# Layer 0 of a two-layer graph network: two tiles of each narrow round fetched by TensorE instead of gathered by GpSimd

**Profiler page.** One profiled execution on the slowest core, in us unless ns is written; L12 is line 12 of the kernel. 1 busy time (PEld: TensorE's weight loads), 2 busy tenths in 40 slices (PEclk: granted clock), 3 DMA queues, 4 the chain that ended last, 5 costly groups with the idle time before them and its releaser, 6 DMA issues.

```text
span 3740.1 us, 66826 instructions
## 1 busy us (share of the span) xinstructions
PE 2391.9 (64%) x16640; PEld 1945.6 (52%) x16641; DVE 2445.8 (65%) x6241; ACT 1277.0 (34%) x3881; POOL 2789.7 (75%) x2950
## 2 busy tenths in 40 slices
PE   5433343444344444444444898989988898999887
PEld 3333333333333333334334677777777777777775
DVE  7444444444466666566665777777777778888886
ACT  4433343434455555555553111111111121111222
POOL 7777777777777777777774777777777777777776
PEclk7555555555555555555556999999999999999997
DMA  4222222222222222222223444344434343444443
GB/s 99 43 42 42 41 44 42 43 42 43 42 44 44 43 43 43 45 42 45 43 45 93 92 92 93 89 96 95 96 91 95 91 96 91 96 95 99 92 95 69
DMA packets 351566, 254.21 MB, mean 68 GB/s; under 512 B 254112, under 2 KB 279153, under 8 KB 351322
## 3 DMA queue, kind: packets, MB, share of 16 engines
q0 software_dynamic: 94016, 146.16, 19.1%
q1 hardware_dynamic: 242688, 99.68, 11.5%
q10 hardware_dynamic: 14618, 6.14, 0.6%
HBM read 244.43 MB, written 7.25 MB: 67 GB/s over the span
## 4 chain that ended last, share of the span: by engine, by line
POOL 60%; issue 24%; PE 6%; DVE 3%; ACT 3%; DMA 1%; ACTq 1%; DVEq 0%; POOLq 0%; SPq 0%
POOL rows L687 60%; PE bank L1071 4%; ACT onehot L739 1%; PE bank L1058 1%; DMA rows<-table,src_i 1%; DMA src_i<-in_src_dram 0%; ACT L781 0%; DVE score L1342 0%; ACTq L732 0%; ACT pair L759 0%; PE bank L953 0%; DVE hot L1485 0%; PE bank L986 0%; PE pair L954 0%; PE bank L1084 0%
## 5 line engine op out<-in xcount | busy, mean ns | idle before, releaser
L687 POOL DMA_INDIRECT rows<-table,src_i x2850 | 2697.3, 946 | 905.3 <-issue 863.4
L1071 PE MATMUL bank<-node,hot 128*128 128x288 bf16 x9310 | 1230.9, 295 | 28.8 <-issue 15.4
L986 PE MATMUL bank<-onehot,rows 128*97 128x72 f32 (+1 forms) x3048 | 584.9, 369 | 808.7 <-ACT onehot L769 808.7
L1071 PEld LDWEIGHTS bank<-node,hot 128*128 128x128 bf16 x9310 | 932.5, 101 | 285.0 <-issue 18.0
L986 PEld LDWEIGHTS bank<-onehot,rows 128*97 128x97 f32 x3048 | 530.8, 281 | 848.2 <-issue 785.6
L1485 DVE TENSOR_SCALAR hot<-node,key 128x642 bf16<-128x642 int16 x1862 | 870.2, 538 | 125.5 <-PE bank L1071 75.4
L891 ACT ACTIVATE pair<-dst_i 128x8 f32<-128x8 int32 x196 | 35.2, 180 | 1175.5 <-DVE rows L1511 926.3
L739 ACT ACTIVATE onehot<-iota,far_dst 128x72 f32 (+1 forms) x1564 | 384.3, 328 | 23.4 <-ACT far_dst L736 0.7
L1320 DVE SCALAR_TENSOR_TENSOR other<-onehot,bank 128x576 f32<-128x576 f32 (+1 forms) x196 | 121.8, 621 | 408.3 <-ACT bank L752 337.2
L1058 PE MATMUL bank<-onehot,rows 128*96 128x40 f32 (+1 forms) x3128 | 308.5, 257 | 102.2 <-DVE acc L1521 52.5
L1058 PEld LDWEIGHTS bank<-onehot,rows 128*96 128x96 f32 x3128 | 297.2, 170 | 124.5 <-issue 102.3
(11 more groups left out here) (202 smaller groups left out, 1921.5 us busy)
## 6 DMA issues: line engine op xcount, KB each, us to landing
attr<-in_edge_attr_dram SPq DMA_DIRECT2D x190, 336.0 KB
rows<-table,src_i POOLq DMA_INDIRECT x2850
node<-in_src_dram SPq DMA_DIRECT2D x195, 64.0 KB
attr<-in_edge_attr_dram SPq DMA_DIRECT2D x190, 48.0 KB
dst_i<-in_dst_dram SPq DMA_DIRECT2D x200, 4.0 KB
src_i<-in_src_dram SPq DMA_DIRECT2D x195, 4.0 KB
src_i<-in_src_dram SPq DMA_DIRECT2D x190, 3.5 KB
dst_i<-in_dst_dram SPq DMA_DIRECT2D x190, 3.5 KB
```

The costliest lines, as they stand in the source:

```text
L687: pool.indirect_dma_start(rows[:, u, j * width:(j + 1) * width], None, table, bass.IndirectOffsetOnAxis(ap=src_i[:, u, j:j + 1], axis=0))\
L986: last = pe.matmul(total[:, 0:w], rows0(u, it)[:, j, 0:D1], wide(weights, w)[:, j, :], start=j == 0, stop=j == most - 1)
L1071: last = pe.matmul(p_got[t], hot[:, c % HOTS, i, t * P:(t + 1) * P], tab[:, a, :, :].rearrange("p k d -> p (k d)"), start=a == 0, stop=a = ...
```

**Timings so far.**

| | before |
|---|---|
| median of 3 runs | 3740.75 us |
| the profiled execution's own time | 3741.97 us |
| its span | 3740.1 us |
| GpSimd busy | 2789.7 us (75%) |
| VectorE busy | 2445.8 us (65%) |
| TensorE matmul busy | 2391.9 us (64%) |
| ScalarE busy | 1277.0 us (34%) |
| chain that ended last | GpSimd gathers 60%, issue 24%, TensorE 6% |
| granted TensorE clock, mean | 0.705 |

**Reference program.**

```python
# layer 0
h = x @ W;  src, dst = edges + self-loops
e = leaky_relu((h @ att_src)[src] + (h @ att_dst)[dst], 0.2)
e = exp(e - segment_max(e, dst)[dst])
alpha = e / (segment_sum(e, dst)[dst] + 1e-16)
x = layernorm(x + tanh(segment_sum(h[src] * alpha[:, None], dst) + bias))
# layer 1
h = gelu(x @ W_pre + b_pre)
aggr = segment_sum(h[src] * edge_attr, dst)
z = x + aggr
y = gelu(gelu(z @ W1 + b1) @ W2 + b2)
out = layernorm(x + z + y)
```

**Change tried.** In rounds 4 to 18 of layer 0 the last tile of the first two groups of a round is fetched by TensorE. During rounds 1 and 2, in nine steps, x with its score column is split into three bf16 parts, kept in buffers that layer 0 does not use otherwise (the edge features' buffer, the tail of x1, part of the one-hot buffer). Each group then carries two of the ten pieces of the fetch for the next round: about 5 blocks each, 49 in a round, with one comparison of 256 indices on VectorE and two matmuls of 294 columns on TensorE for each block. Two banks of the accumulator memory are freed for it, by which the two products of the middle stage share one bank, and the first chunks of the middle stage are held until round 3. Between the layers, the sync engine issues the loads of the fetched tiles' indices after the stores of the table instead of ahead of them.

```diff
+BOOKED0 = 2
+FROM0 = 4
+ERA0 = 10
...
+        flat = [attr[:, :, :].rearrange("p s n -> p (s n)").bitcast(BF16),
+                x1[:, NB:NP // P, :].rearrange("p a d -> p (a d)").bitcast(BF16),
+                hot[:, :, :, :].rearrange("p s i e -> p (s i e)")]
+        ROOM = SLOTS * TILES * D * 2 // (3 * D2), (NP // P - NB) * 2 // 3
+        HOT_B = NB - sum(ROOM)
+        PART0 = 5
...
+        TABLE0 = [(b, e, flat[0], 0) for b, e in shares(0, ROOM[0], 4)] + \
+            [(ROOM[0], ROOM[0] + ROOM[1], flat[1], ROOM[0])] + \
+            [(b, e, flat[2], sum(ROOM)) for b, e in shares(sum(ROOM), HOT_B, 3)]
+        PIECE0 = [NB * c // ERA0 for c in range(ERA0 + 1)]
...
+        def table0_left(k):
+            n = TABLE0[k][1] - TABLE0[k][0]
+            return rowu[:, :, :].rearrange("p r e -> p (r e)")[:, 0:n * D2].rearrange("p (a d) -> p a d", d=D2)
+
+        hot0 = flat[2][:, HOT_B * 3 * D2:HOT_B * 3 * D2 + HOTS * PART0 * BOOKED0 * P]\
+            .rearrange("p (s i e) -> p s i e", s=HOTS, i=PART0)
...
-        p_top, p_topb, p_newp = bank[0][0:WIN, 0:P], bank[1][:, 0:WIN], bank[1][:, P:P + WIN]
+        p_top, p_topb, p_newp = bank[0][0:WIN, 0:P], bank[0][:, P:P + WIN], bank[0][:, P + WIN:P + 2 * WIN]
...
-        p_node, p_node2 = bank[6], bank[7]
+        p_node, p_node2 = bank[6], bank[6]
+        p_got0 = [bank[i][:, 0:3 * D2] for i in (1, 7)]
...
+        def booked0(it, u, w):
+
+            return u < BOOKED0 and in_era(it, w)
...
+        def era_at(it, u):
+
+            return it + 2 if u == SLOTS - 1 else it + 1
+
+        def pieces_at(u):
+
+            return (0, 1) if u == SLOTS - 1 else (2 * u + 2, 2 * u + 3)
+
+        def piece_no(it, u, c):
+
+            return (it + (2 if u == SLOTS - 1 else 1)) * ERA0 + c - FROM0 * ERA0
...
+        SPLIT_AT = ((1, 0), (1, 1), (1, 2), (1, 3), (1, 4), (2, 1), (2, 2), (2, 3), (2, 4))
...
+                    if not attrs and booked0(it, u, ws[0]):
+                        load_split(g, u, e)
+                        return
...
+            def load_src0(it):
+
+                if not first_era(it, SLOTS - 1):
+                    sp.wait_ge(q_src16, it + 2)
+                for k in range(BOOKED0):
+                    sp.dma_start(src_all0[:, k * P:(k + 1) * P],
+                                 src[src_rows(it + 2, k)].rearrange("(p e) -> p e", p=1).broadcast_to([P, P]))\
+                        .then_inc(q_src, 16)
...
-                if u == 0 and it is not ROUNDS:
+                if u == 0 and it is not ROUNDS and not first(it):
                     load_booked_src(it)
                 if first(it) and u == SLOTS - 2:
-                    sp.wait_ge(m_g, MCHUNKS + 1)
+                    sp.wait_ge(m_g, MCHUNKS + 2)
                     store_half(table1, m_st)
-                    sp.wait_ge(m_g, MCHUNKS + 2)
+                    sp.wait_ge(m_g, MCHUNKS + 3)
                     store_end(table1, m_st)
+                    load_booked_src(it)
...
-                    for j in range(TILES - (e is e1 and booked(it, u))):
+                    for j in range(TILES - (booked(it, u) if e is e1 else booked0(it, u, ws[0]))):
...
+            def split0(k):
+                if k > 0:
+                    act.wait_ge(h_rest, k)
+                    act.activation(table0_part(k - 1)[:, :, 1, :], table0_left(k - 1), ACT.Copy).then_inc(h_mid, 1)
+                if k < len(TABLE0):
+                    if TABLE0[k][2] is flat[2]:
+                        act.wait_ge(e0.free, 2 * SLOTS + SLOTS)
+                    act.activation(table0_part(k)[:, :, 0, :], table0_rows(k), ACT.Copy).then_inc(h_hi, 1)
+
+            def shorten_src0(it):
+
+                act.wait_ge(q_src, 16 * BOOKED0 * (it + 3 - FROM0))
+                if not first_era(it, SLOTS - 1):
+                    act.wait_ge(q_hot, (it + 2 - FROM0) * ERA0)
+                act.activation(src16_0, src_all0, ACT.Copy).then_inc(q_src16, 1)
...
+                if split_step(it, u) is not None:
+                    split0(split_step(it, u))
+                if u == SLOTS - 1 and in_era(era_at(it, u), w):
+                    shorten_src0(it)
...
+            def fetch0(it, u, c):
+
+                pe.wait_ge(q_hot, piece_no(it, u, c) + 1)
+                if c == 0:
+                    if first_era(it, u):
+                        pe.wait_ge(h_tab, len(TABLE0))
+                    else:
+                        pe.wait_ge(q_out, it + 2 - FROM0)
+                for i, a in enumerate(range(PIECE0[c], PIECE0[c + 1])):
+                    for t in range(BOOKED0):
+                        last = pe.matmul(p_got0[t], hot0[:, c % HOTS, i, t * P:(t + 1) * P], table0_block(a),
+                                         start=a == 0, stop=a == NB - 1)
+                last.then_inc(q_done, 1)
...
+                if in_era(era_at(it, u), w):
+                    for c in pieces_at(u):
+                        fetch0(it, u, c)
...
             def middle(c, blocks=MB):
                 pe.wait_ge(m_col, c + 1)
+                pe.wait_ge(m_g, c + 1)
...
-                v.memset(ready_n[:, 0:1], 0.0)
+                v.memset(ready_n[:, 0:HELD + 1], 0.0)
                 v.memset(ready_n[:, ROUNDS + 1:ROUNDS + 2], float(MCHUNKS))
                 v.wait_ge(s_v, 7)
-                v.tensor_reduce(ready_n[:, 1:ROUNDS + 1], ready[:, :, :], AX.X, ALU.add).then_inc(s_v, 1)
+                v.tensor_reduce(ready_n[:, HELD + 1:ROUNDS + 1], ready[:, HELD:, :], AX.X, ALU.add).then_inc(s_v, 1)
...
+            def split_rest0(k):
+
+                if k > 0:
+                    v.wait_ge(h_mid, k)
+                    v.tensor_tensor(table0_part(k - 1)[:, :, 2, :], table0_left(k - 1), table0_part(k - 1)[:, :, 1, :],
+                                    ALU.subtract).then_inc(h_tab, 1)
+                if k < len(TABLE0):
+                    v.wait_ge(h_hi, k + 1)
+                    if k > 0:
+                        v.wait_ge(h_tab, k)
+                    v.tensor_tensor(table0_left(k), table0_rows(k), table0_part(k)[:, :, 0, :], ALU.subtract)\
+                        .then_inc(h_rest, 1)
+
+            def taken0(it):
+
+                v.wait_ge(q_done, (it + 2 - FROM0) * ERA0)
+                for k in range(BOOKED0):
+                    last = v.tensor_reduce(rows0(k, it + 1)[:, TILES - 1, :], p_got0[k].rearrange("p (k d) -> p d k", k=3),
+                                           AX.X, ALU.add)
+                last.then_inc(q_out, 1)
+
+            def marks0(it, u, c):
+
+                if c == 0:
+                    v.wait_ge(q_src16, it + 3)
+                if not first_era(it, u) or c >= HOTS:
+                    v.wait_ge(q_done, piece_no(it, u, c) - HOTS + 1)
+                for i, a in enumerate(range(PIECE0[c], PIECE0[c + 1])):
+                    last = v.tensor_scalar(hot0[:, c % HOTS, i, :], src16_0, key[:, a:a + 1], None, ALU.is_equal)
+                last.then_inc(q_hot, 1)
...
+                    if split_step(it, u) is not None:
+                        split_rest0(split_step(it, u))
+                    if u == SLOTS - 1 and in_era(it + 1, ws[0]):
+                        taken0(it)
+                    if in_era(era_at(it, u), w):
+                        for c in pieces_at(u):
+                            marks0(it, u, c)
...
-            prev = groups(v, attend, middle_due, alone=2)
+            prev = groups(v, attend, middle_due, alone=FROM0, apart=1)
...
```

More of the change, by code:

```diff
@@ L214, in gnn, with shares, table0_part, table0_block @@
         got = node[:, at_got:at_got + BOOKED * D].rearrange("p (u d) -> p u d", d=D)
+        flat = [attr[:, :, :].rearrange("p s n -> p (s n)").bitcast(BF16),
[4 more added lines that the diff above has]
+        PART0 = 5
+        assert HOTS * PART0 * BOOKED0 * P + HOT_B * 3 * D2 <= HOTS * PART * HC
+        def shares(a, n, parts):
+            cuts = [a + n * i // parts for i in range(parts + 1)]
+            return list(zip(cuts, cuts[1:]))
+        TABLE0 = [(b, e, flat[0], 0) for b, e in shares(0, ROOM[0], 4)] + \
+            [(ROOM[0], ROOM[0] + ROOM[1], flat[1], ROOM[0])] + \
+            [(b, e, flat[2], sum(ROOM)) for b, e in shares(sum(ROOM), HOT_B, 3)]
+        PIECE0 = [NB * c // ERA0 for c in range(ERA0 + 1)]
+        assert max(b - a for a, b in zip(PIECE0, PIECE0[1:])) <= PART0 and ERA0 == 2 * SLOTS
+        assert all((e - b) * D2 <= RING * CB * D for b, e, _, _ in TABLE0)
+        def table0_part(k):
+            a, b, t, base = TABLE0[k]
+            return t[:, (a - base) * 3 * D2:(b - base) * 3 * D2].rearrange("p (a k d) -> p a k d", k=3, d=D2)
+        def table0_block(a):
+            k = next(k for k, (b, e, _, _) in enumerate(TABLE0) if b <= a < e)
+            return table0_part(k)[:, a - TABLE0[k][0], :, :].rearrange("p k d -> p (k d)")
+        def table0_rows(k):
+            a, b = TABLE0[k][0:2]
+            return x1[:, a:b, :]
+        def table0_left(k):
[3 more added lines that the diff above has]
```

(115 more changed lines are left out.)

**Forecast.** GpSimd's gathers were taken to bound layer 0's narrow rounds, a group's share falling from 10.0 to 9.5 us. Saving 37.5 us less 15 us taken back gave 22.5 us gained: 3718 us, range 3694 to 3775.

**Effect.** New time over old: 1.0129, so slower.

The changed kernel takes 3788.35 us (median of 6 runs, 3784.4 to 3795.25) against 3740.91 us of the kernel before in the same session: a ratio of 1.0129 (95% interval 1.0116 to 1.0142), 47 us slower, and above the top of the predicted range. The profiled execution took 3793.43 us, its span is 3791.5 us.

The account below looks back on a forecast made before the run.

Parts of the forecast that it names:

- the step that failed: Narrow rounds of layer 0: the fetch lengthens TensorE's unbroken work, so its clock rises above 0.50 most of the time.
- 9 us for stretches at half clock: Narrow rounds of layer 0: 9 us taken back from the gain where TensorE's clock would not rise.
- the gathers' 37.5 us: GpSimd, rounds 4 to 18 of layer 0: 30 gathers removed at 1.25 us each save 37.5 us.
- 6 for rounds with a chunk of the middle stage: Layer 0: 6 us taken back for three middle-stage chunks, whose rounds lose their slack.
- 0.78 with 63% busy: Clock evidence: TensorE's clock was 0.78 in a stretch 63% busy, against 0.50 in the narrow rounds at 41%.
- The loop: Narrow-round group, VectorE to TensorE's fetch and back through two buffers: 5.2 + 5.0 + 1.3 = 11.5 us at half clock.
- 8.7 us: Narrow-round group: the VectorE-TensorE path through two buffers takes about 8.7 us at full clock, against GpSimd's 9.5 us.
- The rival that it named: Narrow rounds: clock stays 0.50, 11.5 us rules 75 groups in place of 10.0, about 3850 us; slower given 0.23.

**Why the prediction was wrong.**

Why 3788 us was measured where 3718 us (3694 to 3775) was predicted and 3741 us was the time before.

**The main cause.** The fetch by TensorE ran at half clock, 4.9 us for a group's 20 matmuls, and stood whole inside a loop: VectorE could write the last comparisons of a group only when that fetch had emptied one of its two one-hot buffers, and TensorE's next sums waited for VectorE. So the ordinary steps of a narrow round took 10.1 to 10.2 us and could not be shorter, and the last step of each round took 14.2 us with nothing to catch it up. Ordinary rounds took 54.6 us instead of 50.0, and GpSimd waited 100.8 us for its indices between 230 and 1000 us, against 0.6 before. Parts of that cause were taken away one at a time. With five one-hot buffers instead of two the kernel took 3714.7 us (13 of the 49 table blocks were left out to make room, with the number and size of matmuls and comparisons in the rounds as they were; the clock rose too, to 0.75); with two buffers but a fetch of a third of the columns, 3707.7 us; with two buffers, the full fetch and the clock held up by idle matmuls, 3700.7 us. Any of the three brings GpSimd back as the limit: it waited for indices for 1.8, 0.6 and 3.5 us instead of 100.8. So the savings of these runs do not add up: each part costs time only while the loop is longer than the gathers.

**The clock: the step that failed.** The prediction said that the longer work would raise the clock "for most of the time" and took back 9 us for stretches at half clock. With the gathers' 37.5 us and the 8.8 us of the sync engine's order (below), 3788 us means that some 94 us were lost, where the prediction allowed 15: those 9 and 6 for rounds with a chunk of the middle stage. Idle matmuls that held the clock up brought 88 us back. The mean did rise, from 0.50 to 0.66. But it rose in the wrong place: 1.00 in the 3 us behind a fetch, when TensorE had next to nothing to do, and 0.50 to 0.54 in the fetches themselves. Each time TensorE then stood idle ahead of the next maximum (1.7 us in the ordinary steps, 3.8 us at the end of a round), and the clock was down again before the next fetch. The Trainium skill, "TensorE: Matmul & The Clock Gate", section "HAM oscillation — how this bites in real kernels", tells of a kernel whose every tile starts cold because a wait before it lets the clock fall; this trace agrees, and the run with idle matmuls in the gap is the counter-test (clock 0.82, a fetch of 2.7 us). The prediction read the clock of a busier TensorE from a mean, 0.78 with 63% busy at the start of layer 1. That mean holds stretches at either level (kernel before; us from : to, length, TensorE busy, granted clock, share and GB/s of the DMA engines):

```profile
2020.00:2030.00 10.00, 3.24 (x14) 0.50 1.03 287
2040.00:2050.00 10.00, 10.00 (x90) 1.00 0.38 93
```

The full clock stood where TensorE worked without a break, and in the narrow rounds it does not. The mean did not tell which instructions would get it.

**The loop.** That the loop goes over TensorE's fetch and the two buffers, and that at half clock it exceeds the 9.5 us of the gathers, was in the prediction, as 11.5 us. It measured 10.2 us: TensorE had done the first half of its sums behind the fetch before, so that the second half ended 4.5 us after VectorE's start and not 5.2; the fetch ended 4.2 to 4.9 us later, not 5.0; and five comparisons took 1.1 us, not 1.3. For the full clock the prediction gave 8.7 us, where its own terms are 5.2 + 2.6 + 1.3 = 9.1 us; both are under 9.5, and in the run with idle matmuls steps with a fetch at full clock measured 7.1 us. The rival that it named, the clock at half and 3850 us, was in its mechanism what happened. Its time was 62 us too high: its loop was 1.3 us too long, and the loss at the end of a round was missing from it.

**The end of a round: not seen.** VectorE takes the fetched rows at the end of each round's last group and must wait there for the end of the whole fetch (until 603.86 us in one round of the profile), then reduces two tiles and makes the next round's first comparisons, and only then jumps back to the head of its loop. Its instruction stream stood still there for 2.8 us (605.66 to 608.48 us); comparisons already handed over ran until 606.58, and the engine was idle from then to 608.94, for 2.4 us. Before, such a jump stood for 3.0 us (619.80 to 622.80 us) inside some 4 us in which VectorE waited for gathered rows anyway. With VectorE's rounds written out the kernel took 3764.3 us, so the jump is 24 of the 47 us while the fetch is as slow as it is. The wait itself is harmless once the other steps can be shorter than the gathers: with five buffers the last step still took up to 14.4 us, and the kernel was faster than before.

**The gain from the gathers.** 30 gathers of 1.25 us are 37.5 us, as predicted, but not all of it arrives even where GpSimd sets the time. With the short fetch the kernel was 34.5 us faster than before, of which 8.8 us belong to the sync engine's order: some 26 us remain. A gather took 962 ns on average in that run against 947 ns before, over some 560 gathers about 8 us. The rest stays open.

**The three middle chunks.** The prediction took back 6 us for the rounds with a chunk of the middle stage, since they lose their slack. The three rounds with such a chunk, each together with the next, took 109.2, 116.3 and 112.2 us against 100.1 us each before, where two ordinary rounds of the changed kernel take 109.2. So the chunks cost some 10 us beyond the loop. With the short fetch the same pairs took 95.8 to 98.7 us, so this too is there only while the loop is the limit.

**Between the layers.** The prediction gave the sync engine's new order no time. Put into the kernel before alone, it saves 8.8 us (3733.3 against 3742.2 us), because five broadcast loads and the loads of three groups no longer stand ahead of the table's last stores, which release GpSimd. So the fetch part of the change costs about 56 us.

**What to carry to other kernels.**

When idle time of two engines is filled with work that hands over between them, work out the loop through both with its number of buffers, not the busy time of each, and at the clock that the added work will have when it starts, not at a mean: an engine's slack is used up when the loop reaches the limiting engine's period, and from then on no step can make up for a long one. Before giving up such a change, try more buffers at the hand-off, or matmuls of no use in the gap that loses the clock; here the first turned 47 us of loss into 26 us of gain, in a kernel that left out part of its table to have room for them, and the second into 40 us with nothing left out. A wait or a loop jump that costs nothing in slack costs its full length once the slack is gone, so look for them at the round's end.

**What the runs showed of the hardware.**

- More matmuls made the kernel faster: 88 us by 16 idle matmuls of 128 columns per group (24 at a round's end), about 1.1 us for 16, with the granted clock of the narrow rounds going from 0.67 to 0.82. A fetch of 20 matmuls of 294 columns took 4.89 us at 0.50 and 2.69 us at full clock.
- Unbroken rows of VectorE's comparisons lengthen the gathers that GpSimd issues at the same time. From 230 to 1000 us, gathers before, with five one-hot buffers (ten comparisons in a row) and with the idle matmuls (mostly rows of five):

```profile
L687 POOL DMA_INDIRECT rows<-table,src_i x616 | 583.2, 947 | 187.7 <-issue 187.1 <-DMA src_i<-in_src_dram 0.6
```
```profile
L811 POOL DMA_INDIRECT rows<-table,src_i x604 | 586.3, 971 | 184.1 <-issue 182.2 <-DMA src_i<-in_src_dram 1.8
```
```profile
L808 POOL DMA_INDIRECT rows<-table,src_i x614 | 583.4, 950 | 187.6 <-issue 184.1 <-DMA src_i<-in_src_dram 3.5
```

  The longest single gather was 1.19 us before, 1.74 us with five buffers and 1.78 us with the short fetch. With five buffers the 148 gathers that ran beside a row of comparisons took 1.05 us on average, the other 455 took 0.945 us. The Trainium skill, "SBUF — State Buffer", section "Who interferes with whom", says that VectorE in one of its two-port modes and GpSimd exclude each other at a shared port; these lengthened gathers fit it, but no run here took the mode away.
- A jump back over a round of five groups stopped VectorE's instruction stream for 2.8 us in the profile, and writing the rounds out shortened the last step of a round by 2.4 us.
